# New call orders, PSUM bank sharing by counts, and a choice of engine pair by pair in a four-block convolution kernel

### What is the reference?

```python
# block 0: gated state-space scans along rows and columns, both directions
y = (ssm(rows) + ssm(rows, reverse) + ssm(cols) + ssm(cols, reverse)) * 0.25
h1 = gelu(layernorm(x) @ g1_w.T + g1_b); g = sigmoid(h1 @ g2_w.T + g2_b)
out = g * y + (1 - g) * x
# block 1: maxima over neighbours at distance 2 (up, down, left, right),
# a 1x1 convolution on [x, max - x], batch norm, gelu
# block 2: depthwise 11 x 11 convolution; kernels are 4 shared bumps
# mixed by per-channel weights [96, 4]
kernels = weights @ relu(1 - abs(diff).sum() / radius)
# block 3: 1x1 convolution, 8 x 8 FFT patches times a filter, back,
# depthwise 3 x 3 convolution, gelu(a) * b, 1x1 convolution
```

### Which lines change?

x comes in four loads instead of three: pairs 2 and 3 are loaded by themselves before the late weights, pairs 4 to 7 after them; the first norm has four groups of pairs instead of three. The group products of blocks 1 to 3 all use bank 0, where the projection is, instead of banks 0, 3 and 5. Waits that guard a shared bank take their counts from a table, `BEFORE[a, b][j]`: how many calls of b stand ahead of a's call of pair j in the list of TensorE. Every engine's list is in a new order. Early calls of `keep_clock` go from 18 to 10, of `keep_clock_late` from 11 to 3. Each weighing is a call and a semaphore of its own, and reads x_pix.

Now on VectorE: `order_rows` of pairs 0 and 2; `copy_states(2)`; `copy_change0(1)`; `copy_convolved(0, j)` of pairs 0 and 1; `add_h1_bias` of pairs 0, 2, 3, 5 and 7; `add_v0` of pairs 2, 4 and 5; `add_block0` of pairs 0 to 4; `add_block1` of pairs 0, 2 and 3; all four weighings of pairs 0 to 2 and one of pair 3. The three other weighings of pair 3 and all of pairs 4 to 7 are on GpSimd.

The diff, cut to its core:

```diff
-XW_DVE, XW_POOL = (0,), (1, 2, 3)
...
+BEFORE = {
+    ("project", "gn1"): (0, 0, 0, 0, 1, 3, 3, 4),
+    ("project", "gn2"): (0, 0, 0, 0, 0, 1, 1, 3),
+    ("project", "gn3"): (0, 0, 0, 0, 0, 0, 0, 1),
+    ("gn1", "project"): (4, 5, 5, 7, 8, 8, 8, 8),
+    ("gn1", "gn2"): (0, 1, 1, 1, 4, 4, 6, 6),
+    ("gn1", "gn3"): (0, 0, 0, 0, 1, 2, 4, 4),
+    ("gn2", "project"): (5, 7, 7, 8, 8, 8, 8, 8),
+    ("gn2", "gn1"): (1, 4, 4, 4, 6, 6, 8, 8),
+    ("gn2", "gn3"): (0, 1, 1, 1, 3, 4, 5, 6),
+    ("gn3", "project"): (7, 8, 8, 8, 8, 8, 8, 8),
+    ("gn3", "gn1"): (4, 5, 6, 6, 8, 8, 8, 8),
...
+    ("scan", "change"): (0, 1, 1, 2, 4, 5, 6, 7),
+    ("change", "scan"): (1, 3, 4, 4, 5, 6, 7, 8),
...
-        p_gn0 = (bank[2][0:C, :], bank[3][0:C, :])
-        GROUP_OF = {0: 1, 1: 2, 2: 3}
-        p_gn = (bank[0][0:C, 0:8], bank[3][0:C, 0:8], bank[5][0:C, 0:8])
+        p_gn0 = {0: bank[2][0:C, :], 1: bank[5][0:C, :], 2: bank[5][0:C, :], 4: bank[5][0:C, :]}
+        GROUP_OF = {0: 1, 1: 2, 2: 3, 4: 4}
+        p_gn = bank[0][0:C, 0:8]
...
+            sp.dma_start(x_all[:, 2 * N:4 * N], x[:, 2 * N:4 * N]).then_inc(s["x_third"], 16)
             sp.dma_start(wt[:, EARLY:NW], wts[:, EARLY:NW]).then_inc(s["weights_late"], 16)
-            sp.dma_start(x_all[:, 2 * N:B * PIX], x[:, 2 * N:B * PIX]).then_inc(s["x_rest"], 16)
+            sp.dma_start(x_all[:, 4 * N:B * PIX], x[:, 4 * N:B * PIX]).then_inc(s["x_rest"], 16)
...
             def norm_means(b, j):
                 pe.wait_ge(s[f"gn{b}_e2"], j + 1)
-                if b == 1:
-                    pe.wait_ge(s["proj_read"], min(j + 2, PAIRS))
-                mm(p_gn[b - 1], w("group", 0, C + 1),
+                after(pe, "proj_read", BEFORE[f"gn{b}", "project"][j])
+                for other in (1, 2, 3):
+                    after(pe, f"gn{other}_moments", j if other == b else BEFORE[f"gn{b}", f"gn{other}"][j])
+                mm(p_gn, w("group", 0, C + 1),
                    stats[0:C + 1, b - 1, j % 2, :, :].rearrange("p i (f t) -> p (i f) t", f=2)[:, :, 1:3],
                    start=True, stop=True).then_inc(s[f"gn{b}_group"], 1)
 
             def project(j):
                 pe.wait_ge(s["v0_ready"], j + 1)
                 after(pe, "proj_read", j)
-                after(pe, "gn1_moments", j - 1)
+                for b in (1, 2, 3):
+                    after(pe, f"gn{b}_moments", BEFORE["project", f"gn{b}"][j])
                 mm(p_proj[:, :], w("proj", 0, C), v_hs[j % 3][0:C, :], start=True, stop=True
...
             def convolve(co, j):
+                if (co, j) == (0, 0):
+                    pe.wait_ge(s["filter_kept"], 1)
+                    pe.wait_ge(s["gn0_moments"], 4)
                 if co == 0:
-                    if j == 0:
-                        pe.wait_ge(s["bumps_ready"], 1)
-                        pe.wait_ge(s["filter_kept"], 1)
-                    pe.wait_ge(s["xw_done"], j + 1)
-                    after(pe, "x3_done", j)
+                    pe.wait_ge(s["bumps_ready"], 1)
+                    after(pe, "y_pix0_done", j)
+                    after(pe, "x3_done", BEFORE["convolve", "back"][j])
                 else:
-                    after(pe, "gn3_moments", j)
+                    after(pe, "y_pix1_done", j)
                 for n in range(NPT):
-                    if co == 0 and n == len(XW_DVE):
-                        pe.wait_ge(s["xw_pool_done"], j + 1)
+                    if co == 0:
+                        pe.wait_ge(s[f"xw{n}_done"], j + 1)
                     for ci in range(2):
                         q = P8 * (1 + co - ci)
                         last = mm(p_conv[co][:, 0:NP * C], bumps[:, n, q:q + P8, :].rearrange("p a b -> p (a b)"),
                                   xw[j % 2][:, n, ci, :, :].rearrange("p a b -> p (a b)"),
                                   start=(n, ci) == (0, 0), stop=(n, ci) == (NPT - 1, 1))
-                last.then_inc(s["conv_done"], 1)
+                last.then_inc(s[f"conv{co}_done"], 1)
 
...
             pe.wait_ge(s["warm_set"], 1)
-            keep_clock(2)
             pe.wait_ge(s["weights_first"], 16)
...
             layer_norm_products(0)
             first_norm_means(1, 2)
             keep_clock(2)
+            layer_norm_products(1)
             project(1)
-            spread_filter()
+            keep_clock(1)
+            first_norm_means(2, 4)
+            keep_clock(1)
+            scan(0)
             transpose_h1(0)
             gate_product(0)
-            scan(0)
-            layer_norm_products(1)
-            keep_clock(2)
-            change0(0)
-            first_norm_means(2, PAIRS)
-            scan(1)
-            keep_clock(4)
-            norm_means(1, 0)
+            keep_clock(1)
             transpose_h1(1)
             project(2)
+            change0(0)
+            gate_product(1)
+            project(3)
+            scan(1)
+            layer_norm_products(2)
+            spread_filter()
+            first_norm_means(4, PAIRS)
+            keep_clock(1)
+            norm_means(1, 0)
+            keep_clock(1)
+            scan(2)
             change0(1)
-            gate_product(1)
+            layer_norm_products(3)
+            keep_clock(1)
             block1_centre(0)
+            project(4)
+            block1_maxima(0)
+            scan(3)
+            transpose_h1(2)
+            change0(2)
+            gate_product(2)
+            norm_means(2, 0)
+            transpose_h1(3)
             keep_clock(1)
-            layer_norm_products(2)
-            block1_maxima(0)
-            scan(2)
             norm_means(1, 1)
-            project(3)
-            transpose_h1(2)
-            norm_means(2, 0)
-            keep_clock(2)
-            gate_product(2)
-            change0(2)
+            change0(3)
             transpose_v2(0)
-            layer_norm_products(3)
-            scan(3)
...
             norm_means(3, 7)
             output_product3(5)
             keep_clock_late(1)
             mix_channels3(7)
             to_spectrum(7)
+            from_spectrum(7)
+            output_product3(6)
             keep_clock_late(1)
-            from_spectrum(7)
-            keep_clock_late(2)
-            output_product3(6)
-            keep_clock_late(4)
             output_product3(7)
 
...
-            add_v0(1)
-            add_h1_bias(0)
             block1_deviation()
             layer_norm_factors(1)
-            first_norm_factors(2, PAIRS)
-            add_block0(0)
+            first_norm_factors(2, 4)
             add_h1_bias(1)
-            add_v0(2)
+            add_v0(1)
+            layer_norm_factors(2)
+            norm_factors(1, 0)
+            first_norm_factors(4, PAIRS)
+            layer_norm_factors(3)
             add_v0(3)
-            norm_factors(1, 0)
-            add_block0(1)
-            layer_norm_factors(2)
-            add_block1(0)
-            add_h1_bias(2)
+            norm_factors(2, 0)
             norm_factors(1, 1)
-            add_v0(4)
-            norm_factors(2, 0)
-            weigh_pixels(0)
-            add_block0(2)
-            layer_norm_factors(3)
+            layer_norm_factors(4)
...
+            weigh_pixels(2, 4)
+            weigh_pixels(0, 4)
+            weigh_pixels(3, 4)
+            weigh_pixels(1, 4)
+            add_block0(7)
+            norm_factors(2, 5)
+            norm_factors(1, 6)
             norm_factors(3, 3)
...
+            def add_v0(j):
+                after(dve, "x0v0_done", j)
+                dve.wait_ge(s["v0_ready"], j + 1)
+                after(dve, "x1_done", j - 2)
+                tt(x0v0[j % 3][:, :], x0(j), v_hs[j % 3][0:C, :], ALU.add).then_inc(s["x0v0_done"], 1)
+
+            def add_block0(j):
+                after(dve, "x1_done", j)
+                dve.wait_ge(s["gated_done"], j + 1)
+                dve.wait_ge(s["x0v0_done"], j + 1)
+                after(dve, "x2_done", j - 2)
+                tt(x1[j % 3][:, :], x0v0[j % 3][:, :], gated[j % 2][:, :], ALU.add).then_inc(s["x1_done"], 1)
...
+            def weigh_pixels(n, j):
+                dve.wait_ge(s["bumps_ready"], 1)
+                after(dve, f"xw{n}_done", j)
                 dve.wait_ge(s["x_pix_done"], j + 1)
-                after(dve, "conv_done", 2 * (j - 1))
-                for n in XW_DVE:
-                    last = tt(xw[j % 2][:, n, :, :, :].rearrange("p a b c -> p (a b) c"),
...
```

More of the change, by code:

```diff
@@ L322, in first_norm_means @@
                 pe.wait_ge(s["gn0_e2"], GROUP_OF[a])
-                mm(p_gn0[min(a, 1)][:, 0:8 * (b - a)], w("group", 0, C + 1),
+                after(pe, "gn0_moments", GROUP_OF[a] - 1)
+                mm(p_gn0[a][:, 0:8 * (b - a)], w("group", 0, C + 1),
                    stats0[0:C + 1, a:b, :, :].rearrange("p a i (f t) -> p (a i f) t", f=2)[:, :, 1:3],
@@ L363, in scan @@
                 pe.wait_ge(seq_loaded[j % 2], 32 * (j // 2 + 1))
-                after(pe, "d_read", j)
+                after(pe, "hs_read", j)
```

(146 more changed lines are left out.)

774 lines of the change are left out of this document (391 added, 383 removed), and 9 rows, old and new, of the table BEFORE.

### What did one profiled run look like?

One profiled execution on the slowest core, in us unless ns is written; L12 is line 12 of the kernel. 1 busy time (PEld: TensorE's weight loads), 2 busy tenths in 40 slices (PEclk: granted clock), 3 DMA queues, 4 the chain that ended last, 5 costly groups with the idle time before them and its releaser, 6 DMA issues. The chain is left out here.

```text
span 228.8 us, 3113 instructions
## 1 busy us (share of the span) xinstructions
PE 192.3 (84%) x888; PEld 127.1 (56%) x888; DVE 164.6 (72%) x393; ACT 129.5 (57%) x283; POOL 115.1 (50%) x196
## 2 busy tenths in 40 slices
PE   6969598698788876998988789999679998997853
PEld 2443284235257553786765368796458776944410
DVE  3573795436825665345978998799898999989581
ACT  2018443576984870789569678667555645452410
POOL 8146205817949654664770875762783746120000
PEclk9985758979999995899999999999999999998895
DMA  5049500000000000000000010100001010101011
GB/s 168 13 70 241 127 11 11 11 7 10 18 5 14 0 11 13 0 11 16 0 0 14 11 34 11 36 10 7 0 1 37 0 36 0 36 1 34 0 34 34
DMA packets 8016, 6.28 MB, mean 27 GB/s; under 512 B 6176, under 2 KB 6688, under 8 KB 7904
## 3 DMA queue, kind: packets, MB, share of 16 engines
q1 hardware_dynamic: 8000, 6.09, 11.0%
HBM read 2.94 MB, written 1.57 MB: 20 GB/s over the span
## 5 line engine op out<-in xcount | busy, mean ns | idle before, releaser
L419 PE MATMUL bank<-xw,bumps 128*128 128x192 f32 x256 | 44.8, 328 | 0.0
L419 PEld LDWEIGHTS bank<-xw,bumps 128*128 128x128 f32 x256 | 41.9, 191 | 3.4 <-issue 3.4
L1058 POOL TENSOR_TENSOR xw<-x_pix,weights 128x384 f32<-128x384 f32 x24 | 23.4, 1000 | 9.8 <-ACT x_pix L766 9.8
L1191 DVE BATCH_NORM_STATS2 stats<-x 96x6 f32<-96x256 f32 x48 | 17.8, 410 | 8.8 <-POOL x L1044 8.1
L314 PE MATMUL bank<-zeros 128*128 128x512 f32 x36 | 23.0, 763 | 1.3 <-POOL warm L984 1.3
L1014 POOL TENSOR_TENSOR msq<-moments 96x2 f32<-96x2 f32 x24 | 7.7, 320 | 29.8 <-DVE moments L1202 29.7
L1044 POOL TENSOR_TENSOR x<-x0v,gated 96x512 f32<-96x512 f32 x8 | 10.5, 1314 | 19.5 <-DVE gated L1223 19.5
L1018 POOL TENSOR_TENSOR rstd<-gvar,weights 96x2 f32<-96x2 f32 x24 | 17.9, 746 | 1.9
L1295 DVE SCALAR_TENSOR_TENSOR bank<-above,weights,bank 112x512 f32<-112x512 f32 x24 | 18.0, 752 | 0.7
L1295 DVE SCALAR_TENSOR_TENSOR bank<-below,weights,bank 112x512 f32<-112x512 f32 x24 | 18.1, 752 | 0.5
L331 PEld LDWEIGHTS bank<-stats,weights 97*96 97x96 f32 x48 | 6.9, 171 | 16.6 <-DVE stats L1197 15.0
(11 more groups left out here) (156 smaller groups left out, 461.9 us busy)
## 6 DMA issues: line engine op xcount, KB each, us to landing
out_channels<-x_out SPq DMA_DIRECT2D x8, 192.0 KB, 2.1
x_all<-x_channels SPq DMA_DIRECT2D x1, 1152.0 KB, 11.2
weights<-weights_packed SPq DMA_DIRECT2D x1, 709.0 KB, 8.3
weights<-weights_packed SPq DMA_DIRECT2D x1, 581.0 KB, 4.9
lines<-strip SPq DMA_DIRECT2D x4, 128.0 KB, 3.9
x_all<-x_channels SPq DMA_DIRECT2D x2, 192.0 KB, 4.2
seq<-gu_col SPq DMA_DIRECT2D x8, 32.0 KB, 2.0
seq<-gu_row SPq DMA_DIRECT2D x8, 32.0 KB, 2.0
```

Source lines behind the costliest of these rows:

```text
L419: last = mm(p_conv[co][:, 0:NP * C], bumps[:, n, q:q + P8, :].rearrange("p a b -> p (a b)"), xw[j % 2][:, n, ci, :, :].rearrange("p a b -> ...
L1058: last = tt(xw[j % 2][:, n, :, :, :].rearrange("p a b c -> p (a b) c"), x_pix[j % 2][:, :, :], w("wb")[:, n * C:(n + 1) * C].unsqueeze(1). ...
L1191: last = nc.vector.bn_stats(stats[0:C, b - 1, j % 2, i, :], source[:, i * PIX:(i + 1) * PIX])
```

### What were the times without the change?

| | |
|---|---|
| median of 3 runs | 233.16 us (230.72 to 233.28) |
| profiled execution, its own time | 230.72 us |
| its span | 228.8 us |
| TensorE matmul busy | 192.3 us, 84% |
| VectorE busy | 164.6 us, 72% |
| ScalarE busy | 129.5 us, 57% |
| GpSimd busy | 115.1 us, 50% |
| mean granted TensorE clock | 0.921 |

### What happened to the run time?

The edit saved 7.3% of the run time.

| | before | after |
|---|---|---|
| median of 12 runs each | 231.71 us (228.23 to 234.02) | 217.07 us (212.33 to 220.36) |
| ratio | | 0.927, 95% interval 0.915 to 0.939 |
| profiled execution, its own time | 230.72 us | 218.02 us |
| its span | 228.8 us | 216.1 us |

The kernel is faster by 14.6 us by the medians. The ratio leaves out runs over 1.5% above the fastest of their kernel, which leaves 2 of 12 after the change and 6 of 12 before it; the medians of all runs give 217.07 / 231.71 = 0.937. The kernel after spreads over 8 us, and its times go with the mean granted TensorE clock of the execution: 212.33 us at 0.945, 220.36 us at 0.903.

A forecast was written before the change was run, and what follows sets the result against it. VectorE was taken to set the pace in the later half and waits in the first. Sum: 233 - 16 (less work behind the first tap) + 5 (its delay) = 222 us, range 213 to 231 us.

The forecast's parts named there:

- VectorE's work behind the first tap sets the end: Later half, after the depthwise taps start at 106.5 us: what else VectorE does adds to the end almost one for one.
- 16 us less work behind the first tap: VectorE behind the first tap: fewer weighings (3.4 us), group statistics (6.5 us) and maxima, gates and inputs (6 us).
- the weighings left as forecast: VectorE behind the first tap: six fewer weighings at an estimated 0.56 us each, 3.4 us.
- maxima, gates, inputs: VectorE behind the first tap: about eight fewer passes of maxima, gates and inputs, 6 us.
- the group statistics: VectorE behind the first tap: four fewer, two passes of 0.41 us and small steps, 1.6 us each, 6.5 us.
- 5 us of delay for the first tap: First 100 us: moved work must fit VectorE's idle time, taken to delay the first tap by about 5 us.
- the 13 us that I counted: VectorE ahead of the first tap: some 13 us of additions, weighings and copies taken from GpSimd and ScalarE.
- The rival, early idle time as mere latency and a first tap 20 us later: Before the taps: idle time is chain latency, small group products share the projection's bank; end stays at about 235 us.
- The late products of zeros, called mostly waiting time: Eight of eleven late clock-keeping calls go, two passes of 0.76 us each, mostly out of waiting time.

### Why was the prediction right, and which of its steps were off?

The forecast was 222 us, with a range of 213 to 231; the kernel took 217.07 us, from 231.71 us. The main cause of the 14.6 us is that the stretch behind the first tap (the first of the 64 depthwise passes that end the kernel), which VectorE nearly fills, fell from 122.3 to 109.4 us while the first tap kept its time (106.5 and 106.7 us). VectorE does 19.7 us more ahead of it, in time in which it was idle.

New orders and new engines are both needed for that. With the new orders and all 37 engine choices put back, the stretch behind the first tap was 112.5 us but the tap came at 113.5 us, and the kernel took 227.8 us. With the old orders and the additions and weighings on their new engines, the tap came at 101.1 us but 123.7 us were left behind it, and the kernel took 227.9 us. The new orders shorten the end by 9.8 us and delay the tap by 7.0; the new engines then take 6.8 us of the delay back and 3.1 us more from the end. By the medians each alone is worth about 5 us, together three times that; by the ratios it is 1.6% and 1.0%, against 7.3% together. The four loads, the one shared bank and the fewer early products of zeros are in the first of these and not in the second; the bank and the early products were not run by themselves.

- **VectorE's work behind the first tap sets the end.** I said that this work adds to the end almost one for one. It does: with five weighings put back on VectorE, four of them behind the first tap, its busy time there grew by 2.7 us, the stretch by 3.7 us, and the kernel took 220.59 us. The change takes VectorE's busy time there from 105.4 to 95.4 us and its idle time from 16.9 to 14.0 us.

- **16 us less work behind the first tap: too much.** VectorE's busy time there fell by 10.0 us. The stretch fell by 12.9, because 2.9 us of waiting went too, which I had not forecast: that is luck. By sums of durations the weighings left as forecast (3.3 us against 3.4), and so did maxima, gates, inputs and one block-2 addition (5.6 against 6). The mis-sized term is the group statistics, 6.5 us forecast for four fewer: their 12 that remain took 21.7 us where 16 took 24.7, 3.0 us less. Each has become longer, 1.81 us against 1.54, since its small steps wait for GpSimd: 8.0 us of such waiting in 12 calls, where it was 6.5 us in 16. This goes with the new order and not with the engine of the late weighings: GpSimd does 18 weighings behind the first tap before and after the change, and with four of them back on VectorE a statistics call still took 1.85 us, while with the new engines in the old order it took 1.43 us. The longest case, VectorE and then GpSimd:

```profile
...
147.42 2.24 DVE L1243 TENSOR_TENSOR squares<-stats 96x4 f32<-96x4 f32 x1
149.69 0.16 DVE L1245 SCALAR_TENSOR_TENSOR stats<-stats,squares 96x4 f32<-96x4 f32 x1
...
150.25 0.75 DVE L1461 SCALAR_TENSOR_TENSOR bank<-above,weights,bank 112x512 f32<-112x512 f32 x1
...
```

```profile
...
146.74 2.90 POOL L1110 TENSOR_TENSOR xw<-x_pix,weights 128x384 f32<-128x384 f32 x3
149.78 1.26 POOL L1103 TENSOR_TENSOR x<-x,gelu 96x512 f32<-96x512 f32 x1
...
```

  The squares of 96x4 elements, usually 0.16 us, last 2.24 us and end at 149.66 us, as GpSimd's three weighings do (149.64). A tap, which adds to a PSUM bank, takes its 0.75 us beside a GpSimd addition as it does alone. The Trainium skill, page "SBUF — State Buffer", section "SBUF: two separate sides", says that VectorE and GpSimd share one port pair to SBUF under an exclusive lock, and that a VectorE operation with two inputs in SBUF and a GpSimd operation that reads SBUF shut each other out. By that rule the squares wait and the taps do not; the trace agrees, with 2.24 and 0.75 us. All twelve VectorE calls of this trace that took 0.25 us or more beyond the shortest of their kind end within 0.03 us of the end of a GpSimd operation.

- **5 us of delay for the first tap: not there.** It moved from 106.5 to 106.7 us while VectorE did 19.7 us more ahead of it. The idle time there, 47.3 us before and 27.8 us now, took all of it. The new work is more than the 13 us that I counted, 17.4 us by sums of durations. But a part is paid back by calls that no longer wait for GpSimd: ahead of the first tap calls were lengthened by 6.8 us before the change and are by 2.1 us after it. With the ten early weighings back on GpSimd the lengthening was 6.3 us, VectorE was busy for 78.2 us there instead of 78.9, and the tap came at 110.3 us. With all choices put back it was 14.4 us and the tap came at 113.5 us, with two 0.68 us calls taking 3.54 and 3.66 us. This was left out of the sum, as was the halved time of the additions on the path (0.68 us against 1.27); how much of the 5 us each of them saved is not shown. The errors, 3 us too much for the stretch behind the first tap and 5 us of delay that did not come, went opposite ways, and so the forecast of 11 us less met 12.7 us by the spans: in this the number was better than its terms.

- **The rival, early idle time as mere latency and a first tap 20 us later, did not come.** It took part of its force from the one shared bank for the group products. That part was not run by itself; all that can be said is that with 24 group products in one bank the first tap still kept its time.

- **The load of x was left out of the sum and should not have been.** With the loads as before the kernel took 221.3 us: VectorE's list has the statistics of pairs 2 and 3 ahead of a copy that pair 0 needs, and waits 4.93 us at them. The first tap came at 109.8 us.

- **The late products of zeros, called mostly waiting time, cost and gave little.** With eight more the kernel took 215.74 us, a difference that the intervals do not tell apart. The granted clock of the last stretch was 0.96 instead of 0.50, which made two groups of matmuls on the last chain 1.8 us shorter, and the products stood in front of one of them for 1.1 us.

### What carries over to other kernels?

Where one engine ends the kernel with a serial stretch that fills it, count what its list holds behind the start of that stretch: work taken from there or done ahead of it is worth about its own time at the end, if the engine has idle time ahead. New order, engine choice and loads are to be made together: the order alone or the engines alone gave a third of the gain, and without its load the order lost 4.2 us. Before giving elementwise work to GpSimd, look at what VectorE does meanwhile: VectorE calls on two SBUF operands wait for it, so that ten weighings that left VectorE (5.5 us) relieved it by 0.7 us only, and this shows as long calls and not as idle time. To find it, compare each call with the shortest of its kind.

### What did the runs show of the hardware?

- VectorE calls with two SBUF operands were held until GpSimd's operation on SBUF ended, also through several of them in a row: 3.54 us for a call of 0.68 us, 2.24 us for one of 0.16 us. Taps (0.74 to 0.76 us), statistics passes (one input, 0.40 to 0.42 us) and additions of a PSUM operand (0.67 to 0.68 us) kept their times in the kernel after. GpSimd is held in turn: with all engine choices put back one addition of 1.27 us took 1.71 us, and three weighings 3.34 us instead of 2.90.
- The granted clock was 0.50 over the last 16 us, when TensorE was busy for 6.8 of them, and 0.96 with eight more products of zeros. On the last chain the same matmuls took 2.06 and 2.09 us at the lower clock, 1.24 and 1.14 us at the higher.
- The start of the first tap varied by 2 us between executions whose lists are the same up to there (106.7 and 104.6 us), which is near the 2.6 us that the 16 additions put back cost by themselves. The granted clock from 30 to 45 us was 0.78 and 0.84 in them.
